# A fused stack of four conditioned layers: the quantised input transposed by DMA, with new lists of calls

## The edit

ScalarE now takes the rounded input straight from `cw` into rows of bf16 (`q1_rows`, which lie in the buffer of the layer-0 bias once that is used up), and one transposing DMA per tile moves them to `q_t`. The four TensorE transposes per tile, their PSUM bank and their semaphores go. The bias products of the channel mix use 128 rows throughout instead of 40, so both bias tiles are cleared. Of 52 fillers (products whose result nobody reads), 14 stay. The lists of all engines are put in another order; of these lists only the parts around the change and at the start are shown.

```diff
+        q1_rows = bias[0][:, :].bitcast(bf16).rearrange("p (b n) -> p b n", b=2)
...
+            def send_input(t):
+
+                after(sp, qr_ok, t)
+                after(sp, u_mm, t - 2, NCH)
+                after(sp, g_mm, t - 2, NCH)
+                sp.dma_start_transpose(q_t[t % 2][:, :, :], q1_rows[:, t % 2, :]).then_inc(in_qin, 16)
...
@@ -403,59 +411,63 @@
 
             load_networks(0)
             load_networks(1)
+            load_group(0)
+            load_context()
             load_piece(0)
+            load_group(1)
+            load_x(0)
             load_piece(1)
-            load_group(0)
             load_piece(2)
             load_piece(3)
-            load_context()
-            load_x(0)
-            load_group(1)
             load_piece(4)
             load_group(2)
             load_group(3)
             load_x(1)
...
-            load_piece(13)
+            load_router()
+            scales_to_dram()
             send_down(12)
             send_down(13)
             send_down(14)
-            scales_to_dram()
             load_piece(14)
             load_piece(15)
+            send_input(0)
             scales_to_rows()
+            send_input(1)
             load_row(3)
             send_product(0, 0)
             send_product(1, 0)
             send_product(0, 1)
...
-            def clear_last_bias():
-                g.memset(bias_in[3][:, :].bitcast(fp32), 0.0).then_inc(clear_ok, 1)
+            def clear_biases():
+                for l in (0, 3):
+                    g.memset(bias_in[l][:, :].bitcast(fp32), 0.0).then_inc(clear_ok, 1)
...
             def mixed_bias_high(i):
                 act.wait_ge(mb_ok, i + 1)
-                if i:
-                    act.wait_ge(clear_ok, 1)
+                act.wait_ge(clear_ok, i + 1)
...
             def quantised_input(t):
 
-                after(act, tq_mm, t)
-                after(act, u_mm, t - 2, NCH)
-                after(act, g_mm, t - 2, NCH)
-                s.activation(q_t[t % 2][:, :, :].rearrange("p a b -> p (a b)"),
-                             bank["X1"][:, :].bitcast(i16)[:, 0:H], ACT.Identity, bias=-OFFSET).then_inc(qt_ok, 1)
+                if t == 0:
+                    act.wait_ge(xb_ok[0], TILES)
+                if t >= 2:
+                    act.wait_ge(in_qin, 16 * (t - 1))
+                after(act, rq, t)
+                s.activation(q1_rows[:, t % 2, :], cw[:, :], ACT.Identity, bias=-MAGIC).then_inc(qr_ok, 1)
...
+            quantised_input(0)
             logits_low(1, 2)
-            quantised_input(0)
...
                 after(dve, cond_mm[2], t)
-                after(dve, tq_mm, t - 1)
+                after(dve, qr_ok, t - 1)
...
+            largest_weights(0)
+            bias_of_first()
             keep_attention()
-            bias_of_first()
             split_low(0)
+            weight_scales(0)
             first_diagonal(0)
+            block_diagonals(0, 0)
             first_diagonal(1)
+            largest_weights(1)
+            weight_scales(1)
             split_low(1)
-            block_diagonals(0, 0)
-            largest_weights(0)
...
-                    rows = P if l else BIASK
-                    mm(out, ones[0:rows, 0:P],
-                       bias_in[l][0:rows, t * P:(t + 1) * P][:, None, :].broadcast_to((rows, KH, P)), start=True,
-                       stop=False)
+                    mm(out, ones[:, :], bias_in[l][:, t * P:(t + 1) * P][:, None, :].broadcast_to((P, KH, P)),
+                       start=True, stop=False)
...
-            def turn_input(t, free):
-
-                after(pe, rq, t)
-                freed(free)
-                for k in range(KH):
-                    last = tr(bank["X1"][:, :].bitcast(bf16)[:, k * P:(k + 1) * P], integers(cw[:, k * P:(k + 1) * P]),
-                              ident_b[:, :])
-                last.then_inc(tq_mm, 1)
...
-                after(pe, qt_ok, t)
+                pe.wait_ge(in_qin, 16 * (t + 1))
                 freed(free)
                 gate_or_up(t, c * ICH, "G", g_mm)
...
             warm_up(7)
-            fill(2)
             network_first(0, free=None)
             network_first(1, free=None)
             network_first(2, free=None)
@@ -1808,195 +1809,188 @@
             network_second(1)
             network_second(2)
             attention_logits(0)
-            fill(4)
             attention_logits(1)
             attention_logits(2)
-            fill(24)
             turn_attention(free=None)
+            repeat_attention(free=(att_dve, 0, 5))
+            mix_first(0)
             fill(2)
-            repeat_attention(free=(att_dve, 0, 5))
-            fill(6)
-            mix_first(0)
             cond_turned(0, 0, free=None)
             context()
-            fill(14)
+            fill(12)
+            mix_first(1)
...
             hidden_logits(1, 2, free=(hwt_lo_ok[0], 3))
-            turn_input(0, free=(c_lo_ok[1], 2))
+            cond_rows(1, free=(c_lo_ok[1], 2))
             turn_x(3, free=(cz_ok, 2))
             base(1, 2, 0)
-            cond_rows(1, free=(qt_ok, 0))
             base(1, 2, 1)
             turn_phases(3, free=(xt_ok, 3))
...
```

More of the change, by code:

```diff
@@ L255, in build @@
             sem(n) for n in ("t1_mm", "xt_ok", "t1b_mm", "xp_hi", "xp_lo", "cv_mm", "cz_ok", "t1c_mm"))
-        cw_ok, sq_ok, st, rms_ok, tq_mm, qt_ok = (sem(n) for n in ("cw_ok", "sq_ok", "st", "rms_ok", "tq_mm", "qt_ok"))
+        cw_ok, sq_ok, st, rms_ok, qr_ok, in_qin = (sem(n) for n in ("cw_ok", "sq_ok", "st", "rms_ok", "qr_ok", "in_qin"))
         am_done, rq, warm = (sem(n) for n in ("am_done", "rq", "warm"))
@@ L417, in _ @@
             load_x(1)
+            load_piece(5)
             load_kernels()
+            load_group(4)
+            load_row(0)
+            load_group(5)
             load_x(2)
-            load_row(0)
-            load_piece(5)
-            load_group(4)
             load_piece(6)
             load_piece(7)
-            load_group(5)
             load_group(6)
+            load_piece(8)
             load_group(7)
-            load_piece(8)
-            load_piece(9)
             load_group(8)
             load_group(9)
+            load_piece(9)
+            load_piece(10)
+            load_x(3)
             load_group(10)
-            load_map()
[L434 to L443, removed]
+            load_group(11)
+            load_piece(11)
+            load_group(12)
+            load_group(13)
+            load_row(1)
+            load_group(14)
+            load_row(2)
+            load_piece(12)
+            load_piece(13)
+            load_map()
             send_down(11)
-            load_piece(13)
+            load_router()
+            scales_to_dram()
             send_down(12)
@@ L455, in _ @@
             send_product(1, 0)
+            send_input(2)
             send_product(0, 1)
             send_product(1, 1)
-            load_router()
+            send_input(3)
             send_product(0, 2)
@@ L575, in _ @@
             constants()
+            scale_weights_rest(0)
+            clear_biases()
             mixed_bias(0)
-            mixed_bias(1)
-            scale_weights_rest(0)
             scale_weights_rest(1)
+            scale_weights_rest(2)
+            scale_weights_rest(3)
+            split_low(4)
             diagonal(1)
-            split_low(4)
-            scale_weights_rest(2)
+            scale_weights_rest(4)
             add_bias(0, 0)
-            add_bias(0, 1)
[L585 to L590, removed]
+            scale_weights_rest(5)
+            diagonal(2)
+            split_low(5)
+            split_low(6)
+            split_low(7)
+            split_low(8)
+            scale_weights_rest(6)
+            scale_weights_rest(7)
+            add_bias(0, 1)
             add_bias(0, 2)
[L592 to L595, removed]
+            scale_weights_rest(8)
             split_low(9)
-            scale_weights_rest(8)
             scale_weights_rest(9)
@@ L602, in _ @@
             scale_weights_rest(11)
+            mixed_bias(1)
+            scale_weights_rest(12)
             add_bias(1, 0)
-            scale_weights_rest(12)
+            scale_weights_rest(13)
             add_bias(1, 1)
-            scale_weights_rest(13)
-            add_bias(1, 2)
+            add_bias(0, 3)
             scale_weights_rest(14)
-            add_bias(0, 3)
-            clear_last_bias()
-            split_low(12)
             root_mean_square(0)
             round_input(0)
+            split_low(12)
             split_low(13)
@@ L616, in _ @@
             split_low(15)
-            add_bias(1, 3)
+            add_bias(1, 2)
             root_mean_square(1)
             gated(0, 0)
+            round_input(1)
+            add_bias(1, 3)
             gated(1, 0)
-            round_input(1)
             gated(2, 0)
             gated(3, 0)
-            gated(0, 1)
             round_product(0, 0)
             round_product(1, 0)
+            gated(0, 1)
```

(259 more changed lines are left out.)

159 lines of the change are left out of this document (69 added, 90 removed).

## The program it belongs to

```python
x = x + ffn0(cond0(x, cond))     # per-sample 32x32 channel mix, then base + 2 of 8 LoRA experts
x = x + ffn1(cond1(x, cond))     # grouped convolution over 9 taps, then base + 2 of 8 LoRA experts
x = x + ffn2(cond2(x, cond))     # channel mix, then the quantised gated MLP below
x = x + ffn3(cond3(x, cond))     # channel mix, then base + 8 mapped LoRA experts

def ffn2(x):                     # rows of 512, inner width 1376
    x = x * rsqrt(mean(x * x) + 1e-6) * rmsnorm_weight
    s = max(abs(x)) / 127        # per row
    q = clip(round(x / s), -127, 127)
    gate, up = (q @ Wgq.T) * s * wsg, (q @ Wuq.T) * s * wsu
    h = silu(gate) * up
    q2, s2 = quantise(h)         # per row, in the same way
    return (q2 @ Wdq.T) * s2 * wsd
```

## The kernel as it stood

| what | value |
|---|---|
| time, median of 3 runs | 152.3 us (150.94 to 152.56) |
| the profiled execution: time, span of the slowest core | 150.78 us, 149.1 us |
| spans of the 8 cores | 145.7 to 149.1 us |
| busy: TensorE, VectorE, ScalarE, GpSimd | 136.8, 116.4, 93.7, 82.9 us |
| TensorE busy from 60 to 80, 80 to 100, 100 to 120 us | 18.72, 20.00, 19.14 us |
| DMA share from 60 to 80, 80 to 100 us | 0.93, 0.41 |
| one weight piece, one block of a weight group, one tile of x | 324, 256, 256 KB |

### Its profile

How to read it: one execution, slowest core, us unless ns; L and a number is a source line. 1 busy time by engine, 2 the same in 40 slices (tenths; PEclk the granted TensorE clock), 3 DMA queues, 4 the chain that set the end, 5 groups by cost and what they waited for, 6 DMA issues and landing times.

```text
span 149.1 us, 2838 instructions; the slowest of 8 cores (145.7 to 149.1 us)
## 1 busy us (share of the span) xinstructions
PE 136.8 (92%) x847; PEld 101.5 (68%) x847; DVE 116.4 (78%) x383; ACT 93.7 (63%) x202; POOL 82.9 (56%) x98
## 2 busy tenths in 40 slices
PE   4969899999798997997999999999999999989992
PEld 1655887887587776784677767655656876848781
DVE  3039995997479997899887799997989997568672
ACT  2695545599688979799479654792643791831220
POOL 5013372767737476669367964826759828633300
PEclk9995599999999999999999999999999999999998
DMA  4898989858973978999686930140040031240103
GB/s 98 196 291 279 348 277 255 267 168 181 296 218 103 289 209 260 302 266 196 107 217 152 251 59 0 25 78 0 0 98 1 4 74 23 44 125 4 70 0 141
DMA packets 23320, 22.26 MB, mean 149 GB/s; under 512 B 13447, under 2 KB 15817, under 8 KB 23305
## 3 DMA queue, kind: packets, MB, share of 16 engines
q1 hardware_dynamic: 22935, 21.91, 55.1%
q10 hardware_dynamic: 370, 0.17, 0.5%
HBM read 18.13 MB, written 1.06 MB: 129 GB/s over the span
## 4 chain that ended last, share of the span: by engine, by line
PE 39%; DMA 18%; DVE 17%; ACT 11%; issue 6%; SPq 5%; POOL 2%; DVEq 0%; ACTq 0%
DMA wgu_s<-in_wd 6%; DMA x<-in_x 5%; DMA wd_s<-in_wgu 5%; PE G L1772 4%; PE X L1798 3%; PE X L1656 3%; PE U L1772 3%; DMA q_t<-wslot 3%; PE YA L320 3%; ACT wslot L834 2%; PE YA L322 2%; PE YA L321 2%; DVE down_am L1049 2%; SPq L357 2%; DVE gu L1291 2%
## 5 line engine op out<-in xcount | busy, mean ns | idle before, releaser
L541 POOL TENSOR_TENSOR x<-x,bias 128x512 f32<-128x512 f32 x12 | 15.3, 1280 | 7.0 <-PE X L1656 4.0
L561 POOL TENSOR_TENSOR late<-gu 128x344 f32<-128x344 f32 x16 | 14.6, 921 | 8.1 <-ACT gu L824 7.9
L824 ACT ACTIVATE gu<-gu,s 128x344 f32<-128x344 f32 x16 | 9.1, 578 | 10.1 <-DVE gu L1291 9.9
L1772 PE MATMUL G<-wgu,q_t 128*128 128x344 bf16 x64 | 12.0, 309 | 0.2 <-DVE gu L1291 0.2
L1772 PE MATMUL U<-wgu,q_t 128*128 128x344 bf16 x64 | 12.0, 309 | 0.0
L1798 PE MATMUL X<-wd,q_t 128*128 128x512 bf16 (+1 forms) x44 | 10.8, 380 | 0.6 <-DMA q_t<-wslot 0.6
L320 PE MATMUL YA<-w_both,c_hi 128*128 128x512 f32 x24 | 11.1, 462 | 0.0
L1656 PEld LDWEIGHTS X<-bd,x 128*128 128x128 f32 x64 | 8.9, 208 | 3.0 <-issue 2.7
L1656 PE MATMUL X<-bd,x 128*128 128x128 f32 x64 | 9.7, 300 | 0.4 <-DMA x<-in_x 0.4
L320 PE MATMUL YB<-w_both,c_hi 128*128 128x512 f32 (+1 forms) x24 | 10.0, 419 | 0.1
L524 POOL TENSOR_TENSOR late<-att_t,mix_b 40x512 f32<-40x512 f32 x2 | 2.8, 1398 | 12.6 <-DVE att_t L1089 7.7
(11 more groups left out here) (266 smaller groups left out, 430.5 us busy)
## 6 DMA issues: line engine op xcount, KB each, us to landing
late<-in_wgu SPq DMA_DIRECT2D x12, 256.0 KB, 5.7
wgu_s<-in_wgu SPq DMA_DIRECT2D x7, 256.0 KB, 4.3
wgu_s<-scales SPq DMA_DIRECT2D x4, 344.0 KB, 8.0
gu<-in_w SPq DMA_DIRECT2D x4, 324.0 KB, 7.3
x<-in_x SPq DMA_DIRECT2D x4, 256.0 KB, 8.1
late<-in_wd SPq DMA_DIRECT2D x4, 256.0 KB, 5.6
bias<-in_bias SPq DMA_DIRECT2D x3, 256.0 KB, 10.0
wgu_s<-in_wd SPq DMA_DIRECT2D x3, 256.0 KB, 5.6
```

The source lines that it names most:

```text
L541: g.tensor_tensor(x[:, t, :], x[:, t, :], bias[l][:, :], ALU.add).then_inc(xb_ok[l], 1)
L561: g.tensor_tensor(hh[t % 2][:, c * ICH:(c + 1) * ICH], gu[:, c % 2, 1, :], gu[:, c % 2, 0, :], ALU.mult).then_inc(h_ok, 1)
L824: s.activation(v, v, ACT.Silu, scale=s1[t][:, :]).then_inc(silu_ok, 1)
L1772: last = mm(bank[b][:, 0:ICH], q_t[t % 2][:, k, :], wgu[:, k, at:at + ICH], start=(k == 0), stop=(k == KH - 1))
```

## Measured

The edit cost 2.1% of the run time.

The changed kernel takes 154.21 us (median of 5 runs, 153.81 to 155.82) against 151.75 us for the kernel before (5 runs beside them, 150.94 to 152.56). The ratio is 1.0214 with a 95% interval of 1.0158 to 1.0271: 2.1% slower.

What follows compares the result with a forecast made beforehand. TensorE was taken to bound the stage, busy 136.8 of 149.1 us. Gains of 1.0 (transposes), 0.5 (start) and 0.7 (bank) less 0.7 (scales) made 1.5 us, so 150.8 us, range 147.8 to 154.0 us.

Steps and rivals of the forecast that it cites:

- the sum itself: Whole kernel: 1.0 + 0.5 + 0.7 - 0.7 = 1.5 us gained, giving 150.8 us.
- the bank that the transposes no longer hold: PSUM bank freed by the removed transposes: 0.7 us gained, a guess from four passes of 0.24 and 0.60 us.
- the rule that a later engine costs only when TensorE runs out of other work: Stage the change touches: shortening TensorE's list shortens the kernel; delaying another engine costs only when TensorE lacks other work.
- The case named for the other side: First gate: scales land 4 us late, VectorE holds the gate, TensorE waits, new lists return only 1.5 us; 154.8 us.
- The 0.7 us counted for them: Rows of scales, queued behind the first input transpose some 4 us later: 0.7 us lost, most hidden by other products.
- The transposes: Input transposes: four groups of four leave TensorE, about 1.0 us saved; gates of the tile ahead cover DMA for tiles 1 to 3.
- The start: First tile of x has 0.46 MB less ahead of it; with later weight pieces and attention work, only 0.5 us gained.
- The fillers: Fillers that go stand in waits, so their removal counts as nothing.

## Afterwards

### Why the prediction was wrong

The forecast was 150.8 us, 0.6% below the 151.75 us measured for before in the end; the kernel took 154.21 us, outside the range of 147.8 to 154.0 us.

**The main cause.** The new order of GpSimd's list sets two bias additions of layer 1 and layer 0 back to back, 2.51 us together, at the moment when VectorE copies two numbers per partition for the router. In seven of eight cores the copy stood for 2.9 us instead of 0.17, until both additions were done. TensorE waited 2.4 us for the result behind it, and in five of these cores its granted clock then fell to the lower level (1.2 GHz) for some 3 us, which cost 1.3 to 1.6 us more. With only that copy written as a reduction, the ratio to before went from 1.0214 to 1.0006 (0.9967 to 1.0044). With only the two additions parted, it went to 1.0066 (1.0036 to 1.0096). The same replacement in the kernel before, where one addition and a clearing of 0.52 us held the copy for 1.71 us, gave 0.9964 with an interval that includes 1 (0.9894 to 1.0034).

The Trainium skill, page SBUF — State Buffer, section Who interferes with whom, names a mechanism for this: a VectorE copy can take the port pair that it shares with GpSimd, "Whoever issues first gets the shared pair for the whole instruction; the other **fully blocks**", while a reduction on this chip never contends. The trace agrees: the copy took 2.94 us and the reduction 0.15 us beside the same two additions. That it is this port is taken from the page; the traces show who waited for whom. They also show that the order of issue is not all: the copy was issued ahead of both additions, while GpSimd's scaling before them ran, and still stood until all three were done.

**The step that failed** is the sum itself: it took the new lists as harmless wherever it had no row for them, and even gave them 0.7 us "for the bank that the transposes no longer hold". No run shows those 0.7 us; with the held copy out of the way the new lists are no faster than the old ones. The sum priced TensorE's list, one queue and the start. It started from the rule that a later engine costs only when TensorE runs out of other work, and here TensorE did run out, for 2.4 us and with the lower clock behind it, for which the sum had no term: GpSimd's new order was never laid beside VectorE's, although the old trace had the sign: a copy of 128x2 lasting 1.71 us beside an addition of 1.28 us, on the chain that ended last.

**The case named for the other side gave nearly the right time, 154.8 us, for the wrong reason; that it came close was luck.** It had the rows of scales land 4 us late and hold VectorE at the first gate. They were issued 5.7 us later, but in the slowest core VectorE waited only 0.32 us for them, and the first gate itself already started at 83.17 us for 80.27 us: the loss was there before the scales mattered. With the copy replaced, and the rows still behind the first input transpose, TensorE's wait at the second gate was 0 to 0.5 us over the cores. The 0.7 us counted for them was more than enough.

**The transposes**: they were to save 1.0 us of TensorE's list, with the DMA hidden; right in kind. TensorE's four groups of 0.24 us are gone, and the four DMA transposes landed in 3.1 us, near the 2.8 us taken for them. With the copy replaced, the longest wait of a gate for one was 0.70 us, for the last tile of the slowest core, and in five of eight cores no gate waited. From the last gate group to the end the slowest core takes 0.66 us less than before.

**The start**: wrong in sign. It was to gain 0.5 us from x coming earlier. The first products on x started at 16.46 us instead of 15.38 us in the slowest core, and not because of x: VectorE's reduction over the first weight group (1.26 us) now stands ahead of the copy of the attention, and TensorE waited 1.25 us for that. Over the eight cores they started at 15.9 to 17.3 us instead of 14.7 to 15.9. The prediction mentioned this work and made it too small. What it costs in the end is not shown: with the copy replaced, the first gate starts at the old time.

**The fillers** were counted as nothing, and no run speaks against it. With them put back the ratio was 1.018 (1.0042 to 1.0318), and the products on the first logits started no earlier; the interval is too wide to say more.

**What was left of the gain.** Without the held copy the kernel stands at the time of before and not 1.5 us below it. In the slowest core the first gate starts at the old time (80.43 for 80.27 us), the stage of gates takes 1.4 us longer (41.60 for 40.18 us; 40.0 to 41.6 over the eight cores, for 39.4 to 40.2), and the end 0.7 us less. In that stage VectorE's comparison with two SBUF inputs met a GpSimd addition (1.31 us, against 0.28 us at its shortest in the runs), and TensorE waited 0.96 us. Moving that addition took this wait away and left the ratio at 1.0002, so it alone does not hold the time up. What else does is open.

### What to carry to other kernels

When the lists of several engines are put in another order, lay VectorE's copies and its operations with two SBUF inputs beside GpSimd's new neighbours: a tiny copy can last as long as the GpSimd work that it meets, and two GpSimd calls in a row can both hold it. Look in the trace for an instruction that is many times longer than others of its own form; here another operation with the same result mended it (ratio 1.0006) better than parting the two GpSimd calls did (1.0066). And compare the cores of one execution: one that escaped a collision shows what it costs.

### What the runs showed of the hardware that was not expected

- A waiting VectorE copy did not get in between two GpSimd additions that followed each other at once: it stood through both (62.46 to 65.40 us). With GpSimd idle behind the first it stood through that one (63.17 to 64.87 us). What went with it is the moment: of the copies in these traces, those that began 0.05 to 0.16 us after the start of a GpSimd instruction also stood through the next one or two, while those that began 0.17 us or more after it got through at its end. So in one core of the same execution the copy began 0.33 us after it and took 0.26 us; and with the fillers put back, one that began 0.48 us into an addition ended with it (0.85 us), though GpSimd's next instruction followed at once. Why this is so stays open.
- A copy as small as 128x2 numbers, 0.17 us alone, was held for 2.9 us; a reduction with the same two numbers took 0.15 to 0.16 us in every core.
- A standstill of TensorE of 2.4 us was followed in five of seven cores by the lower level of the granted clock (products at 0.63 instead of 0.40 us) for about 3 us, and in two cores by nothing. Standstills of 1.12 to 1.16 us, in the five held cores of the kernel with the additions parted, were followed by no fall.
